# Another order of the rows of a load in HBM, in a two-layer graph attention kernel on 8 cores

## The chip, the cores and the metric

The kernel runs on all 8 cores of one Trainium2 chip as one program. Each core computes 1024 of the 8192 nodes' output rows, from its own copy of the inputs, and no core waits for another. The metric is device time in microseconds of the slowest core, the median over several executions. The host's reordering of the inputs comes before the launch and is not in the time.

## The reference, cut to what matters

Two graph attention layers with residual and layer norm, on 8192 nodes of 64 features and a dense 8192 x 8192 adjacency of int32 zeros and ones:

```python
def reference(x, adj, L0_gnn_a, L1_gnn_W, L1_gnn_a):
    # layer 0: e[i,j] = leaky(x_i.a[:64] + x_j.a[64:], 0.2); softmax over j where adj[i,j] > 0
    #          x = layernorm(x + relu(attention @ x))
    # layer 1: h = x @ W; the same with slope 0.01 on h; x = layernorm(x + elu(attention @ h))
```

Because each core needs the whole of x after layer 0, it computes layer 0 for all 8192 nodes by itself: it reads the whole adjacency, 8192 x 8192 x 4 bytes = 268 MB. For layer 1 it needs only its own 1024 rows, whose adjacency it keeps in SBUF.

## The kernel before, in words

The adjacency is cut into 8 row groups of 1024 nodes; a group is read in 16 loads. One load is a tile of 128 neighbours (partitions) x 4 blocks of neighbours x 1024 rows of the group: in HBM 128 rows of 4096 int32, 16 KB each and 2 MB together; in SBUF 128 partitions of 4096 bytes, as the load casts to one byte on its way. `load(n)` (line 384) issues load n on POOL's software DMA queue. The first 16 loads go to `own_adj`, where they stay; the other 112 go to a ring of 6 buffers, `adj_sb`. Load n waits until the masks made of load n - 6 are ready (`masks_ready`, written by VectorE), and eight semaphores in turn, `adj_loaded`, tell VectorE that all 16 parts of a load have landed.

From each half of a load VectorE makes two masks (lines 816 and 823) out of the adjacency and the sign that ScalarE has computed (line 711): one for the pairs on the positive branch of the leaky slope and one for the others. PE multiplies the masks with the node features scaled by exponentials (line 566), split in three bf16 or two fp16 parts. So layer 0 of a group is 32 such steps. Between the groups, passes for layer 1 on `own_adj` are put in ("own"), which use no load. The last row group is run in two halves. POOL also computes diagonals and parts of the factors between its loads (lines 406 to 427); `MINUS_BEHIND` and `loads_after` set that order.

Which row of HBM a partition receives is set in two places that must agree. On the host (line 1254) the 128 rows of each load are stored in another order than the partitions have, and the source view of the DMA (line 400) undoes it: `rearrange("(k e) x -> e k x", e=16)` walks e outside and k inside, so that partition 8e + k is read from place 16k + e of the load. The destination walks the 128 partitions in order.

Of the kernel before, what the change touches and what calls it, by code (L numbers as in the profile page):

```python
# [28 lines left out]
P = 128  # L29
# [5 lines left out]
GROUPS = CORES  # L35
GB = BLOCKS // GROUPS
GN = GB * P
HALF = GB // 2
JB = 4
BATCHES = BLOCKS // JB  # L40
# [124 lines left out]
def build(nc, x_rows, adj_t, a0_row, a1, w, w_t, out):  # L165
# [8 lines left out]
    with ctx:  # L174
# [198 lines left out]
        def last_step_of_batch(n):  # L373
            u = max(v for v in range(len(UNITS)) if OF_UNIT_LOADS[v] <= n)
            return FIRST[PASS_OF["rows", u]] + (n - OF_UNIT_LOADS[u] + 1) * JB // SB - 1

        @block.gpsimd
        def _(pool):
# [5 lines left out]
            def load(n):  # L384

                if n >= LOADS:

                    pool.wait_ge(adj_loaded[n % LOADS], 16 * (n // LOADS))
                if n >= BATCHES and n % ADJ_SLOTS == 0 and n < BATCHES + ADJ_SLOTS:

                    pool.wait_ge(u_by_node, len(NODE_U))
                if n < BATCHES:
                    to = own_adj[:, n, :, :]
                else:
                    to = adj_sb[:, n % ADJ_SLOTS, :, :]
                    if n >= BATCHES + ADJ_SLOTS:

                        pool.wait_ge(masks_ready, last_step_of_batch(n - ADJ_SLOTS) + 1)
                pool.dma_start(to.rearrange("p j i -> p (j i)").bitcast(FP8),  # L399
                               adj_t[n * P:(n + 1) * P, :].rearrange("(k e) x -> e k x", e=16))\  # L400
                    .then_inc(adj_loaded[n % LOADS], 16)

            def diagonal(g):
# [41 lines left out]

            pool.wait_ge(x_loaded[0], 16)
            load(0)
            pool.wait_ge(a_loaded, 16)
            multiply_u(0, GB)
# [5 lines left out]
            for n in range(1, 4):  # L455
                load(n)
            multiply_u(U_CUTS[0], U_CUTS[1])
            load(4)
            load(5)

# [805 lines left out]
```

## Time and profile before

| | us |
|---|---|
| median of 3 executions | 857.45 (857.27 to 858.64) |
| the profiled execution | 858.38 |
| its span on the slowest core, core 6 | 856.6 |
| spans of the other cores | 846.9 to 854.7 |
| POOL issues of loads | 16 of 512 KB to own_adj, 112 of 512 KB to adj_sb |

One execution on the slowest core is profiled. The page gives the busy time of each engine, the span in 40 equal slices, the DMA queues, and the chain of waits: from the last instruction back, at each step to what released it. A share of the chain is the share of the span that this engine or line stood on it. DMA share is the mean busy share of the core's 16 DMA engines; it can pass 1.00 a little, as the last packet of a stretch is counted whole and packets overlap. GB/s counts bytes that landed in SBUF, which for the loads are a quarter of the bytes read.

### The profile page before, as it was taken

How to read it: one execution, taken by the hardware profiler on the slowest of the kernel's cores; microseconds unless marked ns; L12 is line 12 of the kernel's file. 1: busy time of each engine (PE TensorE's matmuls, PEld its weight loads, DVE VectorE, ACT ScalarE, POOL GpSimd, SP SyncE). 2: the span in 40 equal slices, each digit the busy share in tenths (PEclk: the TensorE clock that was granted, in tenths of full speed). 3: DMA queues.
4: the chain of work that ended last, by engine and by line, in shares of the span. 5: the costliest groups of instructions: out<-in, count | busy, mean ns of one | idle time of the engine just before them, and what ended most of it. 6: DMA issues, size and time to landing. Idle time of an engine off the chain costs nothing.

```text
span 856.6 us, 21828 instructions; the slowest of 8 cores (846.9 to 856.6 us)
## 1 busy us (share of the span) xinstructions
PE 728.7 (85%) x9391; PEld 697.5 (81%) x9391; DVE 633.8 (74%) x1117; ACT 658.2 (77%) x717; POOL 155.2 (18%) x211
## 2 busy tenths in 40 slices
PE   1697977987978889999888769999999979899992
PEld 0587976887877879899878769999998978899882
DVE  4999766657576576976775466795889567989797
ACT  2877766877777779888787767989998876998960
POOL 3865301002011120110210020110201020021000
PEclk9799999999999999999999999999999999999996
DMA  6999999999999999999999999999999999999600
GB/s 129 74 86 87 89 87 88 89 87 87 84 86 89 85 89 88 86 88 87 86 86 86 86 87 87 77 82 87 88 88 88 89 88 87 85 86 87 67 2 12
DMA packets 20543, 70.99 MB, mean 83 GB/s; under 512 B 3552, under 2 KB 3680, under 8 KB 20320
## 3 DMA queue, kind: packets, MB, share of 16 engines
q0 software_dynamic: 18432, 67.12, 93.0%
q1 hardware_dynamic: 1792, 2.43, 0.9%
q8 instruction: 74, 1.21, 0.6%
q14 instruction: 21, 0.17, 0.1%
q10 hardware_dynamic: 224, 0.07, 0.0%
HBM read 270.66 MB, written 0.26 MB: 316 GB/s over the span
## 4 chain that ended last, share of the span: by engine, by line
DMA 45%; PE 26%; DVE 19%; issue 5%; ACT 2%; POOL 1%; SPq 0%; DVEq 0%; POOLq 0%
DMA adj_sb<-adj_t 40%; PE acc L566 25%; DVE plus_sb L823 4%; DMA own_adj<-adj_t 3%; DVE minus_sb L816 2%; DVE stage L864 2%; DMA x_sb<-x_rows 2%; DVE stage L881 1%; ACT minus_sb L711 1%; DVE plus L993 1%; ACT adj_sb L711 1%; DVE stage L878 1%; POOL stage L321 1%; DVE sums L871 1%; DVE w_pair L1093 1%
## 5 line engine op out<-in xcount | busy, mean ns | idle before, releaser
L711 ACT ACTIVATE minus_sb<-u_rows,uv 128x1024 int8<-128x1024 f32 (+1 forms) x576 | 562.7, 1044 | 102.7 <-PE acc L566 90.5
L566 PE MATMUL acc<-plus,plus_sb 128*128 128x195 bf16 x4480 | 439.2, 251 | 91.5 <-DVE plus_sb L823 88.1
L566 PEld LDWEIGHTS acc<-plus,plus_sb 128*128 128x128 fp8e4 x4480 | 385.3, 99 | 117.2 <-issue 111.3
L566 PE MATMUL acc<-minus,minus_sb 128*128 128x130 f16 x4544 | 312.7, 221 | 0.0
L566 PEld LDWEIGHTS acc<-minus,minus_sb 128*128 128x128 fp8e4 x4544 | 286.3, 98 | 0.6
L816 DVE TENSOR_TENSOR minus_sb<-minus_sb,adj_sb 128x1024 int16<-128x1024 int16 x224 | 162.6, 728 | 138.3 <-DMA adj_sb<-adj_t 126.9
L823 DVE TENSOR_TENSOR plus_sb<-adj_sb,minus_sb 128x1024 int16<-128x1024 int16 x224 | 158.0, 707 | 15.8 <-PE acc L566 15.8
L399 POOL DMA_DIRECT2D adj_sb<-adj_t x112 | 57.9, 518 | 592.0 <-DVE plus_sb L823 574.7
L711 ACT ACTIVATE minus_sb<-u_rows,other_uv 128x1024 int8<-128x1024 f32 x48 | 51.7, 1141 | 11.6 <-PE acc L566 10.9
L816 DVE TENSOR_TENSOR minus_sb<-minus_sb,own_adj 128x1024 int16<-128x1024 int16 x60 | 45.3, 761 | 14.9 <-DMA own_adj<-adj_t 10.9
L823 DVE TENSOR_TENSOR plus_sb<-own_adj,minus_sb 128x1024 int16<-128x1024 int16 x56 | 39.2, 699 | 9.7 <-PE acc L566 9.6
L767 ACT COPY u_rows<-acc 128x512 f32<-128x512 f32 x16 | 9.4, 586 | 26.6 <-PE acc L610 26.6
L729 ACT COPY stage<-acc 128x260 f32<-128x260 f32 (+2 forms) x32 | 11.3, 377 | 15.8 <-PE acc L566 15.8
L321 POOL TENSOR_TENSOR stage<-x_sb,fac 128x512 f32<-128x512 f32 x15 | 19.6, 1310 | 0.0
L610 PE MATMUL acc<-u_rows,ones 128*128 128x512 f32 x32 | 17.2, 619 | 0.0
L864 DVE TENSOR_REDUCE stage<-acc 128x260 f32<-128x780 f32 (+2 forms) x20 | 15.4, 826 | 0.1
L993 DVE CAST plus<-stage 128x520 bf16<-128x520 f32 (+1 forms) x18 | 14.5, 804 | 0.3
L406 POOL TENSOR_TENSOR u_rows<-ident,uv 128x1024 f32<-128x1024 f32 x7 | 14.5, 2068 | 0.1
L566 PE MATMUL acc<-plus,adj_sb 128*128 128x195 bf16 x128 | 12.4, 248 | 2.4 <-DVE stage L855 1.7
L881 DVE TENSOR_TENSOR stage<-stage 128x520 f32<-128x520 f32 (+1 forms) x9 | 13.7, 1518 | 0.3
L566 PEld LDWEIGHTS acc<-plus,adj_sb 128*128 128x128 fp8e4 x128 | 10.8, 98 | 3.1 <-DVE stage L855 1.9
L519 PE MATMUL acc<-stage,ones 128*128 128x512 f32 x4 | 3.5, 1022 | 11.0 <-ACT stage L743 11.0
(165 smaller groups left out, 382.1 us busy)
## 6 DMA issues: line engine op xcount, KB each, us to landing
adj_sb<-adj_t POOLq DMA_DIRECT2D x112, 512.0 KB, 28.3
own_adj<-adj_t POOLq DMA_DIRECT2D x16, 512.0 KB, 27.0
x_sb<-x_rows SPq DMA_DIRECT2D x1, 1024.0 KB, 14.8
x_sb<-x_rows SPq DMA_DIRECT2D x1, 768.0 KB, 8.6
x_sb<-x_rows SPq DMA_DIRECT2D x1, 256.0 KB, 4.3
out<-stage SPq DMA_DIRECT2D x1, 256.0 KB, 3.0
a_row<-a_row ACTq DMA_DIRECT2D x1, 64.0 KB, 5.1
w_ext<-w SPq DMA_DIRECT2D x2, 16.0 KB, 12.8
```

Of the source, the lines that this page charges most:

```text
L321: return engine.tensor_tensor(buffer[:, s, :, 0:F], x_sb[:, blocks, :], wide(fac[:, 2 + s, blocks], F), ALU.mult)
L399: pool.dma_start(to.rearrange("p j i -> p (j i)").bitcast(FP8), adj_t[n * P:(n + 1) * P, :].rearrange("(k e) x -> e k x", e=16))\
L406: pool.tensor_tensor(row_of(g).rearrange("p (b n) -> p b n", b=GB), ident[:, :].unsqueeze(1).to_broadcast([P, GB, P]), u.unsqueeze(2).to_b ...
L566: ins = nc.tensor.matmul(acc[:, bank + b // per_bank, place:place + cols], masks[:, j, column:column + P], parts[:, first + j, :, :].rearr ...
L610: nc.tensor.matmul(acc[:, OTHER, :], ones[:, :], row_of(g)[:, half * BANK:(half + 1) * BANK], start=True, stop=True).then_inc(row_spread, 1)
L711: ins = nc.scalar.activation(rows_view(t, minus_slot(t))[:, j, :], row, ACT.Sign, bias=v)
L729: nc.scalar.copy(kept(stage, piece), part(piece, 0)).then_inc(first_copied, 1)
L816: tt(signs, signs, adjacency(t), ALU.bitwise_and).then_inc(minus_made, 1)
L823: tt(lanes(plus_slot(t)), adjacency(t), lanes(minus_slot(t)), ALU.bitwise_xor)\
L864: nc.vector.reduce_sum(kept(to, PIECES[i]), all_parts(PIECES[i]), AX.X).then_inc(acc_free, 1)
L881: link(tt(num[:, bs, :], num[:, bs, :], tmp[:, bs, :], ALU.add))
L993: ins = nc.vector.tensor_copy(plus[:, :, p, :], rest)
```

## The change

The constant 16 becomes 8 in both places, so that partition 16e + k is read from place 8k + e. Every partition still receives the row that it received before.

```diff
                 pool.dma_start(to.rearrange("p j i -> p (j i)").bitcast(FP8),
-                               adj_t[n * P:(n + 1) * P, :].rearrange("(k e) x -> e k x", e=16))\
+                               adj_t[n * P:(n + 1) * P, :].rearrange("(k e) x -> e k x", e=8))\
                     .then_inc(adj_loaded[n % LOADS], 16)
...
-            "adj_t": np.ascontiguousarray(adj_t.reshape(GROUPS * BATCHES, 16, P // 16, JB * GN).transpose(0, 2, 1, 3))
+            "adj_t": np.ascontiguousarray(adj_t.reshape(GROUPS * BATCHES, 8, P // 8, JB * GN).transpose(0, 2, 1, 3))
             .reshape(GROUPS * BATCHES * P, JB * GN),
```

## Rows read from the trace of the kernel before

**Rows 1.** The page: PE's busy time, and the chain of waits by engine and line.
```profile
PE 728.7 (85%) x9391; PEld 697.5 (81%) x9391; DVE 633.8 (74%) x1117; ACT 658.2 (77%) x717; POOL 155.2 (18%) x211
...
DMA 45%; PE 26%; DVE 19%; issue 5%; ACT 2%; POOL 1%; SPq 0%; DVEq 0%; POOLq 0%
DMA adj_sb<-adj_t 40%; PE acc L566 25%; DVE plus_sb L823 4%; DMA own_adj<-adj_t 3%; DVE minus_sb L816 2%; DVE stage L864 2%; DMA x_sb<-x_rows 2%; DVE stage L881 1%; ACT minus_sb L711 1%; DVE plus L993 1%; ACT adj_sb L711 1%; DVE stage L878 1%; POOL stage L321 1%; DVE sums L871 1%; DVE w_pair L1093 1%
```

**Rows 2.** The page: 40 slices of 21.4 us, a queue, HBM.
```profile
DMA  6999999999999999999999999999999999999600
GB/s 129 74 86 87 89 87 88 89 87 87 84 86 89 85 89 88 86 88 87 86 86 86 86 87 87 77 82 87 88 88 88 89 88 87 85 86 87 67 2 12
...
q0 software_dynamic: 18432, 67.12, 93.0%
...
HBM read 270.66 MB, written 0.26 MB: 316 GB/s over the span
```

**Rows 3.** Stretches of cores 4, 6, 7: length, POOL's issues, clock, DMA share, GB/s.
```profile
core 4: us, POOL busy (x), PEclk, DMA share, GB/s
...
200.00:210.00 10.00, 0.51 (x1) 1.00 1.02 77
...
core 6: us, POOL busy (x), PEclk, DMA share, GB/s
...
15.00:25.00 10.00, 2.65 (x5) 0.62 0.48 49
...
30.00:790.00 760.00, 63.37 (x122) 0.98 1.01 86
...
545.00:555.00 10.00, 1.02 (x2) 1.00 0.90 73
...
795.00:800.00 5.00, 0.00 (x0) 1.00 1.03 88
800.00:805.00 5.00, 0.00 (x0) 1.00 1.02 107
...
core 7: us, POOL busy (x), PEclk, DMA share, GB/s
...
30.00:790.00 760.00, 63.33 (x122) 0.98 1.02 87
...
800.00:805.00 5.00, 0.00 (x0) 1.00 0.13 13
```

**Rows 4.** POOL's issues of loads: ns min/median/max, and us from issue to landing.
```profile
L399 POOL DMA_DIRECT2D adj_sb<-adj_t x112: 510/510/582, 95.5 to 784.7; - x112
L399 POOL DMA_DIRECT2D own_adj<-adj_t x16: 530/556/689, 5.3 to 95.0; - x16
...
DMA to landing us min/median/max: 10.2/28.2/50.2
```

**Rows 5.** Timeline, core 6: start, us, engine, line; in brackets the idle before.
```profile
5.35 0.69 POOL L399 DMA_DIRECT2D own_adj<-adj_t  x1 [3.86 <-DMA x_sb<-x_rows]
...
19.55 1.59 POOL L399 DMA_DIRECT2D own_adj<-adj_t  x3
...
545.38 0.51 POOL L399 DMA_DIRECT2D adj_sb<-adj_t  x1 [22.59 <-DVE plus_sb L823]
552.83 0.51 POOL L399 DMA_DIRECT2D adj_sb<-adj_t  x1 [6.94 <-DVE plus_sb L823]
...
777.53 0.51 POOL L399 DMA_DIRECT2D adj_sb<-adj_t  x1 [1.24 <-DVE plus_sb L823]
784.74 0.51 POOL L399 DMA_DIRECT2D adj_sb<-adj_t  x1 [6.70 <-DVE plus_sb L823]
...
809.39 0.69 DVE L816 TENSOR_TENSOR minus_sb<-minus_sb,adj_sb 128x1024 int16<-128x1024 int16 x1 [1.63 <-issue]
```

**Rows 6.** Waits of the whole span: us in total, times, longest.
```profile
POOL adj_sb L399 <- DVE plus_sb L823: 574.7, 105, 22.6
```

## The prediction, made before the changed kernel was run

> **What bounds the kernel now.** I read the chain of waits first, since a layout change can only matter where a load is on it. In [rows 1] DMA holds 45% of the chain (the loads to adj_sb and own_adj 43%), PE 26% and DVE 19%. PE is busy for 728.7 us of 856.6, so it is the second bound, about 128 us behind. Then the DMA slices and queues [rows 2]: every slice from the second to the 37th stands at 9, the software queue alone fills 93.0% of 16 engines' span, and 67.12 MB land while 270.66 MB are read, four bytes read for each that lands (int32 in HBM, one byte in SBUF). Then the stretches, core by core [rows 3]: from 30 to 790 us core 6 has a DMA share of 1.01 and 86 GB/s, core 7 1.02 and 87 GB/s. So the load stream is saturated from about 25 to 805 us, through the passes that need no load as well, and its length sets the end. A load is 0.524 MB; at 87 GB/s one lands each 6.0 us. A load takes 28.2 us from issue to landing [rows 4], so some 4.7 are in flight at a time.
>
> What limits the stream? The engines are busy all the time, yet their rate is not fixed: in [rows 3] core 6 moves 88 GB/s from 795 to 800 us at a share of 1.03, and 107 GB/s from 800 to 805 us at 1.02, when core 7 is at 0.13 and nearly done. The same busy engines go faster as soon as other cores stop. So packets wait for something that the cores share on the reading side, and the order in which a core's engines walk through HBM can act on that: this is where the change could have an effect of either sign.
>
> The tail is fixed: the last load is issued at 784.74 us, its first VectorE instruction starts at 809.39 us [rows 5], and the remaining 47.2 us hold no load.
>
> **The change part by part.** The bytes, the number of loads (16 + 112) and their order in the program stay. The host's permutation is outside the measured time. Each partition receives the same row as before, so nothing on PE, ACT or DVE changes: 0 us. POOL's part of an issue takes 510 to 556 ns [rows 4], 128 times, some 66 us in all; should other counts in the address pattern make it longer, POOL sits idle 574.7 us ahead of these issues [rows 6], and a reissue that is 0.5 us late is covered by the 4.7 loads in flight; without that cover it would be 128 x 0.5 = 64 us. I take 0.
>
> *The order inside one load.* Read with the 128 partitions cut into 16 runs of 8, one run to an engine, the old view lets engine e read rows e, 16 + e, 32 + e, ...: at its k-th packet all 16 engines stand in one stretch of 16 rows x 16 KB = 256 KB. The new one puts even engines in a stretch of 128 KB and odd engines 64 rows = 1 MB behind it, and an engine's next row lies 128 KB further on, not 256 KB. What that does to the rate stands in no row. Bounds from the nearest rows: below, 107 GB/s, the highest of a stretch at full share; above, 77 GB/s, the lowest (core 4, 200 to 210 us) [rows 3]. On 780 us of stream 77 GB/s costs 780 x (87/77 - 1) = 101 us; 107 would save 780 x (1 - 87/107) = 146 us, of which PE's 728.7 us of work leave at most 128. I take the row nearest to this: 86 to 87 GB/s over 760 us on both cores of [rows 3], that is no change. My reason: with 4.7 loads queued and no wait between them, nothing in the rows holds the 16 engines in step, and engines that have drifted apart by a load read 2 MB apart already.
>
> *How many engines a load uses.* This is the edit that I price. The old source view has an outermost count of 16, the new one of 8 (rows 8k + e, e from 0 to 7 outside); the destination has 128 on both sides. If the split over engines follows that count, a load now goes to 8 engines with 16 rows each, and the next load to the other 8. The trace does not name the engine of a packet, so no row decides. The rate is untouched while both halves have work, but one load then takes twice as long, 0.524 / 43.5 = 12.0 us, and whenever just one half has a load, the core moves at most 107 / 2 = 53.5 GB/s: a load that is alone needs 9.8 us where it took 6.0, 3.8 us lost. Three places have so few loads in flight:
> - Start: from 15 to 25 us the DMA share is 0.48 already [rows 3], since loads 1 to 3 are issued only at 19.55 us [rows 5]; load 0, issued alone at 5.35 us [rows 5], runs beside the x loads (129 GB/s in the first slice [rows 2]). Between 0 and 3.8 us; I take 1.5.
> - The pauses in which no slot comes free: the longest wait of POOL is 22.6 us, to 545.38 us, and the next issue follows 7.5 us later [rows 5]. There core 6 falls to a share of 0.90 and 73 GB/s [rows 3]: the queue runs dry by now. With halves one of them is dry sooner, by up to one load. Between 0 and 2 x 3.8 us; I take 2.
> - End: the last two loads are issued 7.2 us apart (777.53 and 784.74) [rows 5], on different halves; if they end together nothing is lost, else up to 3.8 us. I take 1.5.
>
> Everywhere else the 4.7 loads in flight, two on each half at least, hide it; without that cover each load would take 9.8 for 6.0 us, and the stream would grow by 128 x 3.8 = 486 us. Sum: 1.5 + 2 + 1.5 = +5 us, from 0 to 15. The profiled execution took 858.38 us for a span of 856.6; with 5 us more 863.4. It lies 0.9 us above the median of 857.45, so I forecast 862.5 us.
>
> The Trainium skill, page "DMA: Bandwidth & Descriptors", section "Why a DMA increments its semaphore by 16 and not by 1", states the split in this sense: the number of engines is the largest up to 16 that divides the slowest dimension of both patterns, and a smaller number takes its engines from a round-robin cursor; by it the load here would use 8. No row of the trace before bears it out or speaks against it.
>
> **The rivals.**
> 1. *Nothing changes*: a load keeps its 16 engines and the drift washes the order out. For it: 1.00 to 1.02 of share in all long stretches of [rows 3] whatever the cores are doing. Then 857.5 us.
> 2. *The stream gets faster*, the result on the other side: two narrower stretches suit the shared reading side better than one. For it: the 107 GB/s of core 6 show that the engines have room. Against it: from the third slice on no slice of 21 us is above 89 GB/s while all cores read [rows 2]. One GB/s more, 88 for 87, gives 780 x (1 - 87/88) = 8.9 us less: 848.5 us; it decides as soon as the stream is saturated, at about 25 us.
> 3. *The stream gets slower*: engines that do stay in step now meet 1 MB apart in the same part of HBM, and each packet waits longer. Its price is set by the rate: at 84 GB/s (the 11th slice) [rows 2] 780 x (87/84 - 1) = 27.9 us, 885 us; at 77 GB/s 958 us. The Trainium skill, the same page, section "Latency and other measured facts", speaks for it: copies of rows at a pitch of 512 KiB ran at 207 GB/s, at 2 MiB at 164, and at a padded 4 MiB at 214; were all 16 engines 1 MB apart in step, the mean of the first two would make an estimate of 780 x (214/185.5 - 1), some 120 us more. Only two groups of engines would be so here, and the trace of before does not show the pattern.
> 4. *Halves that overlap*: if consecutive loads on 8 engines shared some of them, a part of the engines would idle all the time; with half of the loads colliding, half of 486 us: about 1100 us.
>
> **How the numbers follow.** Loads on 8 engines at an unchanged rate: 0.42, its own range 857.5 to 872. Nothing changes: 0.20. Faster: 0.20. Slower by the order: 0.16. Overlap: 0.02. What a measurement of this kernel can tell from no change is about 0.2%, 1.7 us: the forecast's lower end (0.02) counts as the same, a sliver of rival 1 (0.01) as faster. Faster 0.21, same 0.21, slower 0.58. The range from 848 to 888 us holds the forecast, rival 1, about two thirds of rival 2 and half of rival 3, 0.82 together.
>
> **What would show it.** Right: DMA share near 0.5 whenever one load alone is in flight; landings in pairs some 12 us apart; 87 GB/s from 30 to 790 us as now; the share under 0.9 near 545 us; the last load's VectorE instruction some 5 us after 809.4. If the GB/s of the long stretch moves by 1 or more, the order of rows acts on the rate and rival 2 or 3 holds. If the share stays at 1.0 and landings are 6 us apart, loads keep 16 engines. A DMA share well under 1 throughout is rival 4. The prediction is wrong if the end moves by more than 15 us or forward.

## The result: 1.6% slower, nearly three times the loss that was forecast

The changed kernel takes 872.30 us (870.50 to 873.44, 5 executions), the kernel before 858.11 us (857.27 to 858.64, 5 executions). The ratio is 1.0157 (95%: 1.0141 to 1.0174), which on 858 us is 13.5 us more; the two medians as they stand are 14.2 us apart, and the ratio is used throughout. Forecast were 862.5 us in a range of 848 to 888: the sign and the range hold, the forecast does not. The profiled execution took 872.3 us, with spans of 859.8 to 870.5 us.

The page of the kernel after, with the span, the 40 slices, the packets and the software queue:

```profile
span 870.5 us, 21828 instructions; the slowest of 8 cores (859.8 to 870.5 us)
...
DMA  6999999999999999799999999999999999999600
GB/s 123 80 88 86 87 85 86 87 87 87 85 86 87 88 84 83 74 82 86 87 86 85 82 89 87 82 81 84 87 87 86 85 87 86 87 83 88 61 2 12
DMA packets 36927, 71.06 MB, mean 82 GB/s; under 512 B 19936, under 2 KB 20064, under 8 KB 36704
...
q0 software_dynamic: 34816, 67.18, 92.4%
...
DMA 43%; PE 25%; DVE 20%; issue 6%; POOL 2%; ACT 2%; another core or an unknown queue 1%; SPq 1%; DVEq 0%; POOLq 0%
```

The same line of packets in the kernel before:

```profile
DMA packets 20543, 70.99 MB, mean 83 GB/s; under 512 B 3552, under 2 KB 3680, under 8 KB 20320
```

Against this and [rows 1, 2] three things stand out. DMA still leads the chain, 43% for 45%. The software queue has 34,816 packets where it had 18,432: 16,384 more, and all the new ones are small, since the page counts 19,936 packets under 512 B, where the page of before counted 3,552. They carry 0.06 MB together, 4 bytes each by the trace's record of every packet. And the DMA slices have a hole: a 7 in the 17th slice (348 to 370 us) at 74 GB/s, where every slice of [rows 2] from the second to the 37th stood at 9.

The number fits exactly: 128 loads x 8 engines x 16 = 16,384. The trace does not name the engine of a packet, so what follows is inferred from the count, and the counts of five further kernels below (e1, e4, e5, e6, e11) fit it too: a load now puts 16 rows on each of 8 engines, and each of the 8 engines that are left out gets one small packet for each row of an engine that works. The loads land in pairs, too. VectorE's first steps in a load-bound stretch of the kernel after, core 7 (start, us, instruction; in brackets the idle time before and what ended it):

```profile
174.74 0.69 DVE L816 TENSOR_TENSOR minus_sb<-minus_sb,adj_sb 128x1024 int16<-128x1024 int16 x1 [4.19 <-DMA adj_sb<-adj_t]
...
187.43 0.69 DVE L816 TENSOR_TENSOR minus_sb<-minus_sb,adj_sb 128x1024 int16<-128x1024 int16 x1 [4.88 <-DMA adj_sb<-adj_t]
...
199.36 0.69 DVE L816 TENSOR_TENSOR minus_sb<-minus_sb,adj_sb 128x1024 int16<-128x1024 int16 x1 [3.25 <-DMA adj_sb<-adj_t]
```

VectorE now waits for data every second load, 12.7 and 11.9 us apart. Its waits from 130 to 305 us (us in total, times, longest), in the kernel before (core 6) and after (core 7):

```profile
DVE minus_sb L816 <- DMA adj_sb<-adj_t: 57.2, 23, 5.6
```

```profile
DVE minus_sb L816 <- DMA adj_sb<-adj_t: 52.3, 14, 6.5
```

In total the wait is no longer; there are fewer and longer ones. So pairs of loads seem to cost nothing while the queue is full (e15 tests it). Where it isn't, they do. Stretches of the kernel after (us, POOL's issues, granted clock, DMA share, GB/s), core 7 and core 5:

```profile
core 7: us, POOL busy (x), PEclk, DMA share, GB/s
15.00:25.00 10.00, 2.22 (x4) 1.00 0.66 67
30.00:790.00 760.00, 70.59 (x120) 0.96 1.01 85
330.00:370.00 40.00, 2.25 (x4) 1.00 0.87 79
540.00:600.00 60.00, 5.83 (x10) 1.00 0.97 82
...
core 5: us, POOL busy (x), PEclk, DMA share, GB/s
150.00:300.00 150.00, 14.26 (x25) 0.93 1.03 86
330.00:370.00 40.00, 2.37 (x4) 1.00 0.93 82
540.00:600.00 60.00, 5.82 (x10) 1.00 0.92 79
```

And the same stretches of core 5 in the kernel before:

```profile
150.00:300.00 150.00, 12.38 (x24) 0.98 1.02 87
330.00:370.00 40.00, 3.25 (x7) 1.00 1.01 88
...
540.00:600.00 60.00, 6.17 (x12) 1.00 1.02 87
```

These show two separate losses. From 150 to 300 us the engines are as busy as before (1.03 and 1.02), yet land 86 GB/s, not 87: something other than bytes takes their time. From 620 to 780 us all eight cores land 86 GB/s, where all eight landed 87. At POOL's two pauses (330 to 370 us, 540 to 600 us) the engines run out of work: share 0.92 to 0.93 on core 5 for 1.01 to 1.02 (mean of the eight cores: 0.93 and 0.95 for 1.01). The pauses themselves are as long as they were; the one of [rows 5] that ended at 545.38 us after 22.59 us now reads so (POOL's timeline, core 7, for core 6 before):

```profile
551.76 0.58 POOL L399 DMA_DIRECT2D adj_sb<-adj_t  x1 [22.20 <-DVE plus_sb L823]
559.22 0.58 POOL L399 DMA_DIRECT2D adj_sb<-adj_t  x1 [6.88 <-DVE plus_sb L823]
```

At the start the share from 15 to 25 us tells little: it spreads over the cores from 0.66 to 0.99, and before from 0.48 to 1.01, of which [rows 3] showed the lowest. VectorE's first mask comes 1.5 us later than before (mean of the cores); e7 asks whether that reaches the end. The last load is issued at 798.3 us and its first VectorE instruction starts at 823.41 us, 25.1 us later; before it was 24.7 us [rows 5].

### The profile page after: what moved, and what is told of

It reads as the page before. It is cut to its first block, busy times and chain, and to the rows that moved or that the text cites. A ratio compares the mean times of both kernels' runs of the same rounds, so it can differ in the third digit from the quotient of the medians.

```text
span 870.5 us, 21828 instructions; the slowest of 8 cores (859.8 to 870.5 us)
## 1 busy us (share of the span) xinstructions
PE 737.0 (85%) x9391; PEld 705.6 (81%) x9391; DVE 632.6 (73%) x1117; ACT 658.5 (76%) x717; POOL 163.3 (19%) x211
## 2 busy tenths in 40 slices
DMA packets 36927, 71.06 MB, mean 82 GB/s; under 512 B 19936, under 2 KB 20064, under 8 KB 36704
## 3 DMA queue, kind: packets, MB, share of 16 engines
q0 software_dynamic: 34816, 67.18, 92.4%
## 4 chain that ended last, share of the span: by engine, by line
DMA 43%; PE 25%; DVE 20%; issue 6%; POOL 2%; ACT 2%; another core or an unknown queue 1%; SPq 1%; DVEq 0%; POOLq 0%
DMA adj_sb<-adj_t 38%; PE acc L566 24%; DVE plus_sb L823 5%; DMA own_adj<-adj_t 4%; DVE minus_sb L816 3%; DMA w_t_sb<-w_t 2%; DVE stage L864 2%; DVE plus L993 1%; POOL stage L321 1%; DVE stage L881 1%; ACT adj_sb L711 1%; DVE stage L878 1%; DVE sums L871 1%; ACT minus_sb L711 1%
## 5 line engine op out<-in xcount | busy, mean ns | idle before, releaser
L566 PE MATMUL acc<-minus,minus_sb 128*128 128x130 f16 x4544 | 317.5, 223 | 0.0
L566 PEld LDWEIGHTS acc<-minus,minus_sb 128*128 128x128 fp8e4 x4544 | 290.9, 99 | 0.7
L399 POOL DMA_DIRECT2D adj_sb<-adj_t x112 | 65.5, 586 | 595.5 <-DVE plus_sb L823 584.6
L816 DVE TENSOR_TENSOR minus_sb<-minus_sb,own_adj 128x1024 int16<-128x1024 int16 x60 | 42.6, 716 | 18.4 <-DMA own_adj<-adj_t 14.5
L406 POOL TENSOR_TENSOR u_rows<-ident,uv 128x1024 f32<-128x1024 f32 x7 | 14.1, 2014 | 0.1
L881 DVE TENSOR_TENSOR stage<-stage 128x520 f32<-128x520 f32 (+1 forms) x9 | 13.7, 1519 | 0.3
## 6 DMA issues: line engine op xcount, KB each, us to landing
w_ext<-w SPq DMA_DIRECT2D x2, 16.0 KB, 12.7
```

The lines of the kernel that those rows point to most:

```text
L406: pool.tensor_tensor(row_of(g).rearrange("p (b n) -> p b n", b=GB), ident[:, :].unsqueeze(1).to_broadcast([P, GB, P]), u.unsqueeze(2).to_b ...
L566: ins = nc.tensor.matmul(acc[:, bank + b // per_bank, place:place + cols], masks[:, j, column:column + P], parts[:, first + j, :, :].rearr ...
L816: tt(signs, signs, adjacency(t), ALU.bitwise_and).then_inc(minus_made, 1)
L881: link(tt(num[:, bs, :], num[:, bs, :], tmp[:, bs, :], ALU.add))
```

## The experiments

Times are given as ratios to the kernel before on the same chip; 0.1% is 0.86 us. Edits are shown against the kernel before unless said otherwise.

### Is it the order of the rows, or the number of engines?

**e1 and e2: 16 engines, two DMAs a load.** By the same reading of the counts, a DMA of 64 partitions with an outermost count of 8 uses 8 engines; two of them, issued back to back, give a load all 16. e1 keeps the order of before. e2 makes the order in HBM that the prediction worked out, two streams of 128 KB 1 MB apart, with 16 engines really walking it at once. The waits on `adj_loaded` become multiples of 32.

```diff
-                pool.dma_start(to.rearrange("p j i -> p (j i)").bitcast(FP8),
-                               adj_t[n * P:(n + 1) * P, :].rearrange("(k e) x -> e k x", e=16))\
-                    .then_inc(adj_loaded[n % LOADS], 16)
+                for h in range(2):
+                    pool.dma_start(to[h * P // 2:(h + 1) * P // 2, :, :].rearrange("p j i -> p (j i)").bitcast(FP8),
+                                   adj_t[n * P:(n + 1) * P, :].rearrange("(k h e) x -> h e k x", h=2, e=8)[h, :, :, :])\
+                        .then_inc(adj_loaded[n % LOADS], 16)
```

In e2 the source of each half is `adj_t[n * P + h * P // 2:n * P + (h + 1) * P // 2, :].rearrange("(k e) x -> e k x", e=8)`, with the host's order to match.

> Each load as two DMAs of 64 partitions, with the order of rows of the kernel before: partition 8E + k at place 16k + E, the first DMA for E = 0 to 7, the second for E = 8 to 15. The outermost count of each source view is 8, and all 16 engines work on a load again if the halves alternate. Theory A (the 14 us are engines: loads on 8 of them, with 16 empty small packets on each engine left out of a load): start and pauses are as in the kernel before, small packets stay, so +2 to +6 us, 860 to 864, about 18,000 or more small packets and a rate near 86 GB/s. Theory B (the 14 us come from the order of rows in HBM): no change, 858.

> The same two DMAs of 64 partitions per load, but with two streams of 128 KB, 1 MB apart: partition 8E + k, E = 8h + e, at place 64h + 8k + e, so 16 engines per load in the order that the change names. Theory A: the same time as the kernel with two DMAs in the old order, 860 to 864. Theory B: the order costs what the changed kernel lost, about 872, and the rate in the long stretch is 85 to 86 GB/s without any dip at the pauses.

Measured: e1 1.0084 (1.0067 to 1.0101), e2 1.0098 (1.0075 to 1.0120). The two orders can't be told apart, so two streams 1 MB apart cost nothing that shows here. But both lose more than half of what the change loses, and more than the 2 to 6 us expected, though each load has all 16 engines. The queue and core 5 of e1:

```profile
q0 software_dynamic: 36864, 67.19, 93.9%
...
150.00:300.00 150.00, 27.43 (x50) 0.97 1.02 86
330.00:370.00 40.00, 6.22 (x12) 1.00 1.02 85
540.00:600.00 60.00, 12.15 (x22) 0.97 1.02 86
```

The pauses hold no dip any more (1.02), and the 86 GB/s at full share have stayed, with 16,384 small packets more than its 256 DMAs need.

**e3: 8 engines, the window of before.** One DMA per load on 8 engines, but the rows of two consecutive loads interleaved in HBM, so that both halves of the engines walk one 256 KB window.

```diff
-                               adj_t[n * P:(n + 1) * P, :].rearrange("(k e) x -> e k x", e=16))\
+                               adj_t[n // 2 * 2 * P:(n // 2 + 1) * 2 * P, :]
+                               .rearrange("(k l e) x -> l e k x", l=2, e=8)[n % 2, :, :, :])\
```

> One DMA per load with outermost count 8, as in the changed kernel, but the rows of two following loads are interleaved in HBM: partition 16e + k of load n at place 16k + 8(n mod 2) + e of a pair of loads (4 MB), so that the two loads that run side by side walk through one stretch of 256 KB, as the 16 engines did before. Theory A: as the changed kernel, 870 to 874. Theory B: as the kernel before, 858, or at most 862 for the start.

Measured: 1.0126 (1.0106 to 1.0146). That is a little under the change's 1.0157, which had run on another chip, so it was run again as e10 beside the change itself (e9), on one chip:

> The changed kernel once more, beside the next two on one chip: 1.4 to 1.7% over the kernel before, by every theory.

> Loads on 8 engines with the rows of two loads interleaved, so that both halves walk through one stretch of 256 KB (as e3), beside the changed kernel on one chip. If the place of the rows in HBM has a part in the loss, it is 2 us or more under the changed kernel; if it is without effect, both lie within 1.5 us.

e9 1.0157 (1.0137 to 1.0177), e10 1.0149 (1.0131 to 1.0167): no difference. With 8 engines to a load, these two orders of the rows can't be told apart, and the loss goes with the 8 engines. e3 and e10 are one kernel and read 0.23%, 2 us, apart on two chips, so a difference of that size between runs on two chips can't be told from noise.

**e4: 16 engines, another order.** Plain order, each engine with 128 KB of its own (`adj_t[n * P:(n + 1) * P, :]` as the source).

> The 128 rows of a load in HBM in the order of the partitions, one plain DMA: 16 engines per load, each walking through 128 KB on its own, so 16 streams 128 KB apart instead of one of 256 KB. No small packets beyond those of the kernel before. Theory A: the order of rows is without effect, 856 to 860. Theory B: the order acts on the rate, and 16 streams are worse than two: over 872; or it acts the other way and is under 850.

Measured: 1.0058 (1.0039 to 1.0077), between the two expectations, at 18,432 packets and with no dip. So an order can cost something after all, only not the one that the change brings. **e12** tried a second one on 16 engines: rows of two loads interleaved, so that an engine steps 512 KB.

> 16 engines per load and one DMA as in the kernel before, but the rows of two following loads interleaved: partition 8E + k of load n at place 32k + 16(n mod 2) + E of a pair, so 16 engines stand in one stretch of 256 KB and an engine's next row is 512 KB further on, not 256 KB. The natural order (16 stretches) cost 0.6% at 16 engines. If the width of the joint stretch is what counts, no change, 858 to 860; if the step of one engine counts, over 862 or under 856.

Measured: 1.0075 (1.0053 to 1.0097). Spans and clocks of its cores, in the profiled execution, the slowest of six:

```profile
core 0: 867.7 us, clock 0.971
core 1: 867.6 us, clock 0.962
core 2: 853.5 us, clock 0.975
core 3: 856.0 us, clock 0.980
core 4: 862.0 us, clock 0.967
core 5: 863.0 us, clock 0.979
core 6: 854.9 us, clock 0.971
core 7: 857.5 us, clock 0.959
```

In the profiled execution of the kernel before, cores 0 to 7 had 852.8, 850.0, 846.9, 849.8, 854.7, 849.6, 856.6 and 851.1 us. Cores 0 and 1 are 15 and 18 us longer, the others 2 us shorter to 13 us longer. In e12 the cores are long in pairs: over its six executions the two cores of 0 and 1, 2 and 3, 4 and 5, 6 and 7 had spans 1.9 us apart on average, any two cores 4.6 us; in the 17 executions of the kernel before on that chip it was 3.4 and 3.0 us. Which pair is long changes from one execution to the next. What makes these two orders slow was not found.

### What do the small packets cost?

**e11: two DMAs, hardly any more small packets.** As e1, but each DMA of 64 partitions has an outermost count of 16 (`.rearrange("(k e) x -> e k x", e=16)` on each half of the load), so that no engine is left out. The rows keep the order of before, as in e1. If the second DMA itself made e1 slow, e11 is as slow; if the small packets did, it is not.

> Two DMAs of 64 partitions per load, but each with an outermost count of 16: 16 engines take 4 rows each, partition 64h + 4E + k at place 64h + 16k + E, so the 256 KB stretch of the kernel before stays. No engine is left out, and only 16 small packets per load are added (2048 in all) where the two DMAs with count 8 added 18,432. Theory A (small packets): +1 us, 858 to 861. Theory D (a second DMA per load costs, not its small packets): +7 us as with count 8.

Measured: 1.0020 (1.0006 to 1.0033). The queue and core 5:

```profile
q0 software_dynamic: 20480, 67.13, 92.8%
...
150.00:300.00 150.00, 24.15 (x48) 0.99 1.02 87
540.00:600.00 60.00, 12.05 (x24) 1.00 1.02 86
```

e1 and e11 are 16,384 packets apart and 0.64% in time: 5.5 us (3.6 to 7.4 by the two intervals), 0.34 us for 1,000. They ran on two chips. The 87 GB/s are back from 150 to 300 us. It also shows that twice as many issues by POOL (48 for 24 in this stretch) cost some 0.2%, the 2,048 further packets included.

e1 and e11 also differ in the engines per DMA, 8 and 16, so the two runs by themselves don't show that the small packets take the time. The records of the single packets do, in the kernels before and after. Below, the time of the records is summed over a core and divided by its 16 engines; what is left of a stretch is idle time, and it is negative where records overlap. Mean of the eight cores, us:

| | before | after |
|---|---|---|
| end of the last 4,096-byte packet | 804.6 | 818.1 |
| records of 4,096-byte packets (16,384) | 791.5 | 791.6 |
| records of 4-byte packets of the loads (2,048; 18,432) | 2.8 | 12.1 |
| records of the other queues | 13.7 | 14.1 |
| left of 0 to 30 us | 6.8 | 6.4 |
| left of 300 to 400 and 520 to 620 us, the pauses | -3.0 | 3.4 |
| left of the last 16 us | 2.8 | 4.0 |
| left of the rest, the full stretches | -10.0 | -13.5 |

The stream ends 13.5 us later. The packets that carry rows take the same time as before, so the new order does nothing to them; in e4 they take 801.1 us and in e12 799.7. The small packets take 9.3 us more, 9 ns each at the median, and records overlap by 3.5 us more in the full stretches: that leaves 5.8 us, beside 5.5 from e1 and e11. The pauses lose 6.4 us and the last 16 us lose 1.2. e9, the change run again, has 5.3 for the small packets in this way, 5.3 for the pauses and 1.1 for the end, of 12.6.

**e5 and e6: four engines.** e5 puts 4 in place of 16 in both lines (one DMA, 4 engines). e6 issues four DMAs of 32 partitions, each with a count of 4, so that a load has 16 engines, and still adds small packets.

> The change taken one step on: the constant is 4, partition 32e + k at place 4k + e, one DMA per load, outermost count 4. Theory A (three terms: small packets on the engines that a load leaves out, about 0.39 us per 1000 of them as two DMAs per load showed with 18,432 more and +7.25 us; fewer engines at the start and in the pauses; the order of rows nothing): 12 x 32 = 384 small packets per load more, 49,152 in all, +19 us, and a load that runs on 4 engines costs over twice the 7 us of 8 engines at start and pauses: 890 to 905. Theory C (small packets are free, the loss is all waiting for narrow loads): dips of the DMA share at start and pauses only, the rate between them 87 GB/s, 873 to 885.

> Each load as four DMAs of 32 partitions in the order of rows of the kernel before, outermost count 4 each, so 16 engines per load in all. Theory A: 4 x (96 + 16) = 448 small packets per load for 16, 55,296 more in all, 3.0 times those of two DMAs: +22 us, 879 to 883, with the rate down by some 2.5% everywhere and no dips at the pauses. Theory C: what two DMAs lost was something else (their second issue on POOL, 0.5 us for each): a rate of 87 GB/s at full share and some dips where POOL is late.

Measured: e5 1.0656 (1.0634 to 1.0678), above what was expected; e6 1.0322 (1.0306 to 1.0339), above it as well. The queue and core 5 of e6:

```profile
q0 software_dynamic: 73728, 67.34, 94.8%
...
150.00:300.00 150.00, 52.51 (x93) 0.98 1.03 84
...
540.00:600.00 60.00, 18.71 (x33) 1.00 1.03 84
```

and of e5:

```profile
q0 software_dynamic: 67584, 67.31, 88.9%
...
330.00:370.00 40.00, 3.38 (x5) 1.00 0.81 72
540.00:600.00 60.00, 5.43 (x8) 0.97 0.82 71
```

In e6 the engines are full at the pauses too, and land 84 GB/s. 55,296 more packets than before come with 27.6 us, 0.5 us for 1,000: more than in proportion to e1, but the three further DMAs of each load are in it. By this price, an estimate, some 49,000 of them stand for about 24.5 us of e5's 56.3; the other 32 us come with dips to 0.81 at the pauses. Both losses grow with fewer engines, each with its own mark in the rows.

### Where do narrow loads lose time?

These mix loads on 8 and on 16 engines in one kernel. `runs_of(n)` gives 16 or 8 for load n, in line 400 (`e=runs_of(n)`) and, load by load, on the host. In e7, for instance:

```diff
+def runs_of(n):
+    return 16 if n < 16 else 8
...
-                               adj_t[n * P:(n + 1) * P, :].rearrange("(k e) x -> e k x", e=16))\
+                               adj_t[n * P:(n + 1) * P, :].rearrange("(k e) x -> e k x", e=runs_of(n)))\
```

**e7: the start on 16 engines** (loads 0 to 15), the rest on 8. **e8: the loads at the two pauses on 16** (50 to 60 and 83 to 93), the rest on 8.

> The changed kernel, but the first 16 loads in the order of the kernel before, on 16 engines; the other 112 on 8 engines. Theory A: the start term (the landing of load 0 is 4 us later in the changed kernel) goes, and an eighth of the small packets: +9 us, 867 to 869. Rival: the start is hidden, as VectorE and PE have other work there, and only an eighth of the small packets goes: +12 to +13.

> The changed kernel, but loads 50 to 60 and 83 to 93, those in flight around the two long pauses of POOL, in the order of the kernel before, on 16 engines. Theory A: the DMA share stays at 1.0 from 330 to 370 and from 540 to 600 us, and the 4 to 5 us lost there go, with a sixth of the small packets: +8 us, 866 to 868. Rival: PE is the bound in these stretches, and nothing but a sixth of the small packets is gained: +12 us.

Measured: e7 1.0161 (1.0147 to 1.0175), e8 1.0138 (1.0117 to 1.0159). With the start back on 16 engines nothing is gained (0.3 us lost, between 2.2 lost and 1.5 gained), which is near the rival of the expectation. In e7 VectorE is level with the kernel before at 100 us, and some 6 us late (mean of the cores, from the starts of its steps) once the first narrow loads land: the first one of a pair takes the time of two. e8 gains 1.6 us, no more than the noise of 2.3, and 1.0 of it would be its 2,816 packets. That looked as if the pauses did not matter either. But in e8 VectorE comes to the pause late as before, since the loads ahead of it are narrow, and core 5 still dips at the first pause:

```profile
330.00:370.00 40.00, 2.09 (x4) 1.00 0.96 84
540.00:600.00 60.00, 5.89 (x11) 1.00 1.00 85
```

Three runs were added to settle this. **e13** widens the turned-back stretches by six loads ahead of each pause (44 to 60 and 77 to 93 on 16). **e14** is the reverse of e8: only 50 to 60 and 83 to 93 on 8. **e15** has only loads 16 to 49 on 8, which end ahead of the first pause.

> The changed kernel, but loads 44 to 60 and 77 to 93 on 16 engines in the order of the kernel before: six loads ahead of each long pause more than in the run that turned only the pauses back (1.38%). Theory E (narrow loads land in pairs, so VectorE and PE enter a pause late by most of a load; the pause then ends later and the queue runs dry): VectorE is in step again before the pause, the dips go, and with 34 of 128 loads without their small packets about +7 us, 865 to 867. Rival F (each narrow load costs its share wherever it is): 94/128 of the loss, +10 us, 868 to 870.

> The reverse: only loads 50 to 60 and 83 to 93 on 8 engines, all others on 16. Small packets 2816 more, +1 us. Theory of the prediction (a half runs dry inside the pause): +4 to +6 us, 863 to 865, with the DMA share under 1 from 330 to 370 and 540 to 600 us. Theory E or F: +1 to +2.5 us.

> Only loads 16 to 49 on 8 engines, the first saturated stretch up to the pause; small packets 4352 more, +1.5 us. Theory E: VectorE enters the first pause 4 to 6 us late and the DMA share dips from 330 to 370 us; this lateness stays to the end, +5 to +6 us, 864. Theory of the prediction (loss only inside the pauses and at the ends): +1.5 us, 860.

Measured: e13 1.0083 (1.0054 to 1.0113), e14 1.0052 (1.0030 to 1.0074), e15 1.0024 (1.0003 to 1.0045). Core 5 of e13 and of e14 at the pauses:

```profile
330.00:370.00 40.00, 2.60 (x5) 1.00 0.95 82
540.00:600.00 60.00, 6.47 (x12) 1.00 1.02 88
```

```profile
330.00:370.00 40.00, 2.94 (x5) 1.00 0.98 84
540.00:600.00 60.00, 6.23 (x11) 1.00 0.95 82
```

e15 loses 2.1 us with 34 narrow loads, 1.5 of it for their 4,352 packets: narrow loads in a stretch whose queue is full cost hardly more than that. VectorE enters the first pause 6 us late (mean of the cores) and is 1 us late behind it: what it is late by does not reach the end, where 5 to 6 us were expected by theory E. e14 loses 4.5 us with only 22 narrow loads, 1.0 for packets, so 3.5 for being narrow at the pauses, as the prediction's theory in the expectation had it. e13 wins 6.4 us back of the change's 13.5, 1.5 in packets and 4.9 more; the twelve loads that it has on 16 beyond e8 gain 4.7 us, 0.5 of it in packets. Each of these differences has an interval of some 2 to 3 us to either side. DMA share at the two pauses, mean of the eight cores:

| | 330 to 370 us | 540 to 600 us |
|---|---|---|
| before | 1.01 | 1.01 |
| after | 0.93 | 0.95 |
| e8 | 0.95 | 0.99 |
| e13 | 0.96 | 1.02 |
| e14 | 0.99 | 0.96 |
| e15 | 0.99 | 1.02 |

At the second pause the dips and the time go together: the loads ahead of it count, as e13 against e8 shows, and so do those in it (e14). At the first pause they don't: e13 still dips, and e15, which enters it late, hardly does. Why is open.

e15 also answers a rival that the rows of the change suggest, TensorE's clock. Over all executions and cores the mean granted clock is 0.966 in the changed kernel, and PE's busy time rose from 728.7 us [rows 1] to 737.0 on the slowest core. In e15 the clock is 0.966 as well (0.973 in the kernel before on that chip), and e15 loses only 2.1 us; and in the stretches of both pauses, where the change loses most, the clock is 1.00, its upper level of 2.4 GHz, before and after.

## Why the prediction was wrong

**What held.** DMA bounds the kernel, before and after. A load goes to 8 engines: the count of packets fits this exactly, and landings come in pairs 12 us apart, as worked out from 0.524 / 43.5. The bytes, the masks and PE's work stayed. POOL's issue took 576 ns at the median for 510 [rows 4], 8 us in all, beside 584.6 us of idle time; e11, with twice the issues, shows that this is hidden for the most part. The loss at the pauses is there, with its mark. The Trainium skill, page "DMA: Bandwidth & Descriptors", section "Why a DMA increments its semaphore by 16 and not by 1", gives the count of engines as the largest up to 16 that divides both slowest dimensions, from a cursor that goes round; the 34,816 packets and the alternating pairs agree.

**The step that failed** is the price of 8 engines, and in it first the sentence "The rate is untouched while both halves have work". The rate at full share went from 87 to 86 GB/s, because the loads on 8 engines bring 16,384 small packets. By e1 against e11 these cost 5.5 us, by the packet records 5.8, and the sum had no term for them; the forecast's whole loss was 5 us. The second failure is a size: the pauses, taken at 2 us, lost 6.4 us of the stream. I had priced the split by the work that each engine gets, and not asked what the engines that get none are given.

**The terms that were there**, by what was measured:

| term | forecast, us | by the runs, us | by the packet records, us |
|---|---|---|---|
| small packets | not in the sum | 5.5 (e1 against e11) | 5.8 |
| start | 1.5 | 0 (e7) | -0.4 |
| pauses | 2 | 3.5 (e14) to 4.9 (e13) | 6.4 |
| end | 1.5 | about 0.4 (25.1 for 24.7 us to the last step) | 1.2 |
| sum | 5 | 13.5 in all, 9.4 to 10.8 of it placed | 13.0 of 13.5 |

The pauses were undersized: I let the queue run dry sooner "by up to one load" in the one row near 545 us, took 2 of 7.6 us, and did not count that the loads ahead of a pause act on it too (e13 against e8) and that the first pause (330 to 370 us, 1.01 before) would dip as well. The bound of 2 x 3.8 us holds what was measured. The start was priced at a place that has slack: VectorE does begin 1.5 us late, but putting the first loads back on 16 engines moved nothing at the end. The runs that mix widths leave about 3 us without a place; the packet records give it to the pauses and the end. Whether the losses of narrow loads add up these runs can't tell: e8 and e14 together make 1.90% for the change's 1.57%, a difference within the noise.

**The rivals.** *Nothing changes* falls at once by the packets. *Faster* fell. *Slower by the order* is the one that my list of signs would have picked: a rate of the long stretch that moves by 1 GB/s, it said, means that the order acts on the rate. The rate did move, 86 for 87, and it was not the order: e1 and e2, and e9 and e10, are alike across orders, and the packets that carry rows take as long after as before (791.6 for 791.5 us). Sign and cause had been tied together too fast. The sentence drawn there from the Trainium skill, same page, section "Latency and other measured facts", has rows at a pitch of 2 MiB slower than at 512 KiB; no run here had that pitch within a load, and the streams 1 MB apart of e2 cost nothing clear of noise beyond e1. *Overlapping halves* would have had a low share throughout; it is 1.01.

**The order that the prediction worked out**, two streams 1 MB apart within a load, does not come about: with 8 engines a load is one window of 128 KB, and two loads are read side by side. e2 is the kernel that has the two streams.

## What to carry to other kernels

An address pattern that reorders rows can change how many engines a DMA uses: look at the count of packets and their sizes ahead of anything else. If small ones have come in, a saturated stream pays for them even where no engine idles. Price a narrower transfer at the places where few are in flight, and look at the loads ahead of them too; what is lost at a place with slack behind it is given back, as at the start here.

## What the runs showed of the hardware that was not expected

- A load on 8 of 16 engines brings 128 further packets of 4 bytes, as many as 16 on each engine left out; their records last 9 ns at the median. On a saturated stream they cost 0.34 us for 1,000 (e11 to e1), and 0.5 us for 1,000 at 55,296 with three further DMAs a load (e6).
- With 16 engines the order of rows can cost 0.58% (e4) or 0.75% (e12) at a full DMA share and the same 18,432 packets, in e12 by pairs of cores, and the packets that carry rows take longer; on 8 engines two orders were 0.08% apart (e9, e10). Why is open.
- Doubling the number of DMAs at the same bytes and engines costs 0.20% (0.06 to 0.33) here (e11).
